# Four more PSUM banks for batch 0's projections, shift rows behind the products, and another order of TensorE's waits

## The chip, the cores and the metric

One core of one Trainium2 chip runs the whole program. The metric is the device time of one execution in microseconds (us), the median of three runs. TensorE multiplies matrices, VectorE (DVE), ScalarE (ACT) and GpSimd (POOL) compute on what it leaves in PSUM or on SBUF, and SyncE (SP) issues the DMAs. Every engine works off a list of instructions of its own, in order; between engines there are only semaphores.

## What is computed

Four layers work on x (4 batches, 256 tokens, 128 features). Cut to what matters here, the first is

```python
h = layernorm(x) * (1 + scale) + shift              # scale, shift from the condition
q, k, v = split(h @ W_qkv)                          # 16 heads of 64
p = softmax(q @ k.T * 64 ** -0.5)                   # 256 x 256 per head
x = x + gate * (p @ v @ W_out + b_out)
x = x + gate2 * (gelu(h2 @ W1 + b1) @ W2 + b2)      # h2: the same norm, other scale and shift
```

Layer 1 is a small graph attention (20 keys, edge masks), layers 2 and 3 are attentions with 16 heads of 8 (layer 3 causal). All are computed for each batch, one layer after another.

## The kernel before, in words

**The order of the work.** A planner (`schedule`) lays out 422 steps ahead of the build. In each step some phases take a tick: heavy ones, which are `gv(b)` (the projections of layer 0: eight blocks G of q and k, two heads each, then four blocks V) and `attention(layer, b)`, and light ones (norm, project, mlp, layer 1, and so on). Each engine walks the same plan (`walk`) and emits its own part of each tick. TensorE, ScalarE and VectorE have their own order inside a step: TensorE does the heavy phases first, the others the light ones first. Attention of a batch begins two ticks after its `gv` and runs beside it; it takes two ticks for each of its steps i.

**One head of attention.** In layer 0, heads go in pairs. `score_pair` (L1464) multiplies a pair's scores into two PSUM banks, VectorE takes the negative row maxima from them (L1124). After four heads it splits the maxima into a high and a low bf16 part (L1149, L1151) and TensorE turns them (`shift_rows`, L1475) into another of these banks, from which ScalarE copies them as `mT` (L908). `turned_pair` (L1512, L1517) multiplies the scores again, transposed, with the shift added by a second small product, ScalarE takes the exponential (L920) into one of three `pt` slots, POOL adds the two halves (L706), and `values` (L1541, L1552) multiplies the probabilities with V and sums them. Pair scores come at even i, their transposed form six steps later (`ST_LAG`), the products of a pair at odd i eight steps later (`PV_LAG`); the shift rows of a group of four heads come at i = 3, 7, 11 and 15, in the first of the two ticks of the step.

**The PSUM banks.** Of eight banks, 0 and 1 (`S_BANK`) serve in turn, in the order of `S_PLAN`, for all of: the turned weights W of the first step (L1377), the blocks G (L1415) and V (L1425), the scores s and the shift rows mT. Whoever writes waits until the last user but one has been read (`wait_s_bank_free`): G by VectorE (L1100), and V half by ScalarE (L894), half by VectorE (L1109). Banks 2 and 3 (`ST_BANK`) hold transposed scores, 4 and 5 (`O_BANK`) the products, 6 and 7 (`W_BANK`) the light phases. In batch 0, banks 2 to 5 stand empty until the first `turned_pair`, but for the first modulation product (L1368), which uses bank 2.

**Waits on TensorE.** An instruction carries one wait itself; it is the one that is written first in the source. The others stand in separate wait instructions ahead of it, two in each.

Of the kernel before, what the change touches and what calls it, by code (L numbers as in the profile page):

```python
# [17 lines left out]
NT = T // 128  # L18
# [269 lines left out]
def s_plan():  # L288

    plan = []  # L290

    def gv(b):
        plan.extend(("W", n) for n in range(W_PARTS if b == 0 else 0))
        for n in range(H // 2):
            plan.append(("G", n, b))
            yield
        for t in range(NT):
            for name in ("V by act", "V by dve"):
                plan.append((name, t, b))
                yield  # L300

    def attention(*a):
        for i in range(STEPS):
            plan.extend(("s", U_BASE[a] + h) for h in score_heads(a[0], i))
            g = mT_step(a[0], i)
            if g is not None and a[0] == 0:
                plan.append(("mT", G_BASE[a] + g))
            yield
            if g is not None and a[0] != 0:
                plan.append(("mT", G_BASE[a] + g))  # L310
            yield

    walk(dict(gv=gv, attention=attention))
    return plan


S_PLAN = s_plan()
S_BANK_OF = {key: n % 2 for n, key in enumerate(S_PLAN)}


def o_at(layer, i):
# [62 lines left out]
def cond_seq_kernel(nc, x_t, adj, w0, wqk0, w1, w2, w3, wp2, wproj3, vecs, rows, out_t):  # L384
    with ExitStack() as ctx:
# [200 lines left out]
        def s_bank(*key):  # L586
            return psum[:, S_BANK + S_BANK_OF[key], :]

        def wait_s_bank_free(pe, *key):

            at = S_PLAN.index(key)
            if at >= 2:
                kind, n, *b = S_PLAN[at - 2]
                if kind == "W":
                    pe.wait_ge((w_by_act, w_by_dve)[n % 2], n // 2 + 1)
                    return
                reader, of_batch = {"s": (max_done, 0), "mT": (mT_ready, 0), "G": (g_ready, H // 2),
                                    "V by act": (v_by_act, NT), "V by dve": (v_by_dve, NT)}[kind]
                pe.wait_ge(reader, n + 1 + (of_batch * b[0] if b else 0))

        def w_heads(n):

# [5 lines left out]
        with nc.Block() as block:  # L608
# [400 lines left out]
            def _(dve):  # L1009
# [17 lines left out]
                def first_mods():  # L1027

                    dve.wait_ge(mods_full, 1)
                    setup(nc.vector.tensor_tensor(raw[:, 0:6, :], psum[:, 2, 0:6 * B].rearrange("p (c b) -> p c b", b=B),  # L1030
                                                  col(0, "mods", 0, 6).unsqueeze(2).broadcast_to([128, 6, B]), ALU.add))
                    for base, sc, sh, gate, bias in ((SC0A, 1, 0, 2, "b_out0"), (SC0B, 4, 3, 5, "b2_0")):
                        nc.vector.tensor_scalar(mods_all[:, base, :], raw[:, sc, :], 1.0, None, ALU.add)
                        nc.vector.tensor_copy(mods_all[:, base + 1, :], raw[:, sh, :])
                        nc.vector.tensor_copy(mods_all[:, base + 2, :], raw[:, gate, :])
                        setup(nc.vector.tensor_scalar(mods_all[:, base + 3, :], raw[:, gate, :], col(0, bias), None, ALU.mult))
                    nc.vector.tensor_scalar(bq1s[:], col(0, "bq1", 0, 2), float(DH) ** -0.5, None, ALU.mult)
                    nc.vector.tensor_tensor(bout1[:], col(0, "bout1", 0), col(0, "bout1", 1), ALU.add).then_inc(mods_ready, 1)
# [316 lines left out]
            def _(pe):  # L1355
# [5 lines left out]
                def first_mods():  # L1361

                    pe.wait_ge(mod_in, 16)
                    pe.wait_ge(vec_in, 16)
                    pe.wait_ge(silu_ready, 1)
                    for c in range(6):
                        at = W0_AT["mod"][0] + D * c
                        ins = nc.tensor.matmul(psum[:, 2, B * c:B * c + B], w0s[:, at:at + D], silu[:, 0, :],  # L1368
                                               start=True, stop=True)
                    ins.then_inc(mods_full, 1)  # L1370

# [8 lines left out]
                def norm(name, b):  # L1380
                    n = NORMS.index(("norm", name, b))
                    if x_before(("norm", name, b)):
                        pe.wait_ge(x_ready, x_before(("norm", name, b)))
                    else:
                        pe.wait_ge(x_loaded[b], 16)
                    key = ("tok", name, b)
                    wait_free(pe, key)
                    for t in range(NT):
                        ins = nc.tensor.transpose(bank(key)[:, t * 128:(t + 1) * 128], xT[:, b, t * 128:(t + 1) * 128],
                                                  ident[:])  # L1390
                    done(ins, key)
                    if (name, b) == ("0a", 0):
                        first_mods()
                        for part in range(W_PARTS - 1):
                            turn_weights(part)
                    for _ in range(FM_TICK):
                        yield
                    key = ("fm", name, b)
                    wait_free(pe, key)
                    pe.wait_ge(xn_ready, NT * (n + 1))  # L1400
                    for t in range(NT):
                        ins = nc.tensor.transpose(bank(key)[:, t * 128:(t + 1) * 128], xn[:, t, :], ident[:])  # L1402
                    done(ins, key)
                    yield

                def gv(b):
                    if b == 0:
                        turn_weights(W_PARTS - 1)
                    pe.wait_ge(h_ready, h_after("0a", b))
                    for n in range(H // 2):  # L1410
                        if b == 0 and n % 2 == 0:
                            pe.wait_ge((w_by_act, w_by_dve)[n // 2 % 2], n // 4 + 1)
                        wait_s_bank_free(pe, "G", n, b)
# [15 lines left out]
                def attention(layer, b):  # L1429
# [25 lines left out]

                    def score_pair(pair):

                        pe.wait_ge(gb_ready, H // 2 * b + pair[0] // 2 + 1)
                        for h in pair:
                            wait_s_bank_free(pe, "s", u_base + h)  # L1460
                        for q in range(NT):
                            for h in pair:
                                half = slice(DH0 * (h % 2), DH0 * (h % 2 + 1))
# [4 lines left out]
                                    ins.then_inc(s_full, 1)  # L1468

                    def shift_rows(g):  # L1470
                        wait_s_bank_free(pe, "mT", g_base + g)
                        pe.wait_ge(m2_ready, g_base + g + 1)
                        dst = s_bank("mT", g_base + g)[:, 0:T // 2].bitcast(BF16)
                        for q in range(NT):
                            ins = nc.tensor.transpose(dst[:, q * 128:(q + 1) * 128], m2[:, (g_base + g) % 2, q, :],  # L1475
                                                      identb[:])
                        ins.then_inc(mT_full, 1)

                    def scores_t(h):
# [1 line left out]
                        u = u_base + h  # L1481
                        g, j = g_base + h // GH, h % GH
                        bk = psum[:, ST_BANK + u % 2, :]
                        pe.wait_ge(pt_ready, u - 1)
                        if j == 0:
                            pe.wait_ge(mT_spread, g - FIRST_LATE_G + 1)
                        for k in range(NT):
                            lhs, rhs = stacks[:, b % ROOMS, 1, h, k * 128:(k + 1) * 128], stacks[:, b % ROOMS, 0, h]
                            q0 = k * 128 if layer == 3 else 0
# [7 lines left out]
                    def turned_pair(pair):  # L1497
# [7 lines left out]
                            pe.wait_ge(mT_ready, g + 1)  # L1505
                        if u == 0:
                            pe.wait_ge(more_consts, 1)
                            pe.wait_ge(mods_ready, 1)
                        for k in range(NT):
                            for h in pair:  # L1510
                                half = slice(DH0 * (h % 2), DH0 * (h % 2 + 1))
# [10 lines left out]
                    def values(heads):  # L1522

                        m = 128 // hpo
                        q0 = 128 if layer == 3 else 0
                        if heads[0] == 0 and layer == 0:
                            pe.wait_ge(v_by_act, NT * (b + 1))
                            pe.wait_ge(v_by_dve, NT * (b + 1))
# [3 lines left out]
                        bk = psum[:, O_BANK + o % 2, :]  # L1532
                        if heads[0] % hpo == 0 and o >= 2:
                            pe.wait_ge(o_done, o - 1)
                        pe.wait_ge(pt_ready, u_base + heads[-1] + 1)
                        for k in range(NT):
                            for h in heads:
                                at = m * (h % hpo)
# [20 lines left out]
                    for i in range(STEPS):  # L1559
# [5 lines left out]
                        elif heads:  # L1565
                            scores(i)
                        g = mT_step(layer, i)
                        if g is not None and layer == 0:
                            shift_rows(g)
                        yield  # L1570
                        if g is not None and layer != 0:
                            shift_rows(g)
# [5 lines left out]
                        n = PV_GROUP[layer]  # L1578
                        if 0 <= i - PV_LAG < H and (i - PV_LAG) % n == n - 1:
                            values(range(i - PV_LAG - n + 1, i - PV_LAG + 1))  # L1580
                        yield

                def late_mods():
# [56 lines left out]
                def layer1(b):  # L1640
# [41 lines left out]
                    for tick in range(L1_TICKS):  # L1682
# [22 lines left out]
                        if tick in L1_TURN:  # L1705
                            w = L1_TURN.index(tick)
                            key = ("wT", w, b)
                            wait_free(pe, key)
                            pe.wait_ge(wgt_ready, first + w + 1)
                            for c in range(4):  # L1710
                                ins = nc.tensor.transpose(bank(key)[:, c * 128:(c + 1) * 128],
                                                          wgt[:, w % 2, 4 * c:4 * c + 4, :].rearrange(
# [82 lines left out]
```

## Time and profile before

| | us |
|---|---|
| device time, median of 3 runs | 497.58 (495.26 to 500.75) |
| profiled execution, first to last instruction (span) | 493.2 |
| TensorE busy | 409.7 (83%) |
| VectorE busy | 310.3 (63%) |
| ScalarE busy | 280.2 (57%) |
| POOL busy | 175.7 (36%) |

The profile shows one execution. Its span leaves out what lies ahead of the first instruction and behind the last; its own device time isn't listed apart, so the median stands 4.4 us above the span. A busy share is a mean over stages that have different limits.

### The profile page before, as it was taken

How to read it: one execution, taken by the hardware profiler on the slowest of the kernel's cores; microseconds unless marked ns; L12 is line 12 of the kernel's file. 1: busy time of each engine (PE TensorE's matmuls, PEld its weight loads, DVE VectorE, ACT ScalarE, POOL GpSimd, SP SyncE). 2: the span in 40 equal slices, each digit the busy share in tenths (PEclk: the TensorE clock that was granted, in tenths of full speed). 3: DMA queues.
4: the chain of work that ended last, by engine and by line, in shares of the span. 5: the costliest groups of instructions: out<-in, count | busy, mean ns of one | idle time of the engine just before them, and what ended most of it. 6: DMA issues, size and time to landing. Idle time of an engine off the chain costs nothing. (4 is left out here: it accounts for less than half of the span.)

```text
span 493.2 us, 9361 instructions
## 1 busy us (share of the span) xinstructions
PE 409.7 (83%) x3196; PEld 260.5 (53%) x3196; DVE 310.3 (63%) x846; ACT 280.2 (57%) x596; POOL 175.7 (36%) x226
## 2 busy tenths in 40 slices
PE   6767888899889998889978788787788888899965
PEld 5424453556446554455646455345355666666644
DVE  3756686754674456826575766867698877676621
ACT  2333454384454755436745775456667575877754
POOL 7503211231362422775378222723242322321210
PEclk9999899999999999999998989879899999999997
DMA  5960113000000000120013030001232313310000
GB/s 153 314 62 0 24 16 47 2 0 1 0 1 2 1 1 17 41 73 2 1 36 89 8 105 24 1 1 47 82 88 81 92 36 101 80 56 11 3 12 11
DMA packets 35007, 21.25 MB, mean 43 GB/s; under 512 B 22928, under 2 KB 31504, under 8 KB 34704
## 3 DMA queue, kind: packets, MB, share of 16 engines
q1 hardware_dynamic: 34960, 20.65, 16.3%
q8 instruction: 26, 0.43, 0.4%
q14 instruction: 21, 0.17, 0.1%
HBM read 16.97 MB, written 3.67 MB: 42 GB/s over the span
## 5 line engine op out<-in xcount | busy, mean ns | idle before, releaser
L920 ACT ACTIVATE pt<-psum 128x512 f32<-128x512 f32 (+1 forms) x192 | 106.1, 558 | 94.4 <-PE psum L1517 46.8
L1124 DVE TENSOR_REDUCE negm<-psum 128x2 f32<-128x512 f32 x128 | 84.5, 683 | 37.9 <-PE psum L1446 23.7
L706 POOL TENSOR_TENSOR pairsum<-pt 128x256 f32<-128x256 f32 x64 | 46.8, 732 | 141.2 <-ACT pt L920 137.7
L717 POOL COPY big<-mT 32x1024 bf16<-32x1024 bf16 x32 | 33.2, 1038 | 118.3 <-ACT mT L912 117.9
L1492 PE MATMUL psum<-big 128*128 128x256 bf16 (+1 forms) x256 | 50.4, 266 | 4.8 <-POOL big L717 3.7
L1121 DVE TENSOR_REDUCE negm<-psum 128x3 f32<-128x384 f32 x64 | 34.8, 554 | 15.2 <-PE psum L1452 14.5
L1512 PE MATMUL psum<-big 64*128 64x256 f32 x256 | 39.7, 401 | 2.5 <-ACT pt L920 2.4
L1165 DVE TENSOR_TENSOR oT<-psum,rden 128x256 f32<-128x256 f32 x64 | 26.5, 415 | 18.4 <-ACT rden L936 17.8
L1541 PE MATMUL psum<-pt,room 128*64 128x256 f32 x256 | 35.6, 400 | 0.0
L1415 PE MATMUL psum<-hT,pt 128*128 128x256 f32 x128 | 33.0, 393 | 1.4 <-DVE negm L1124 1.3
L1541 PE MATMUL psum<-pt,vpad 128*32 128x256 f32 (+1 forms) x512 | 32.6, 374 | 1.6 <-DVE oT L1165 1.6
L1044 DVE SCALAR_TENSOR_TENSOR xT<-psum,mods_all,xb 128x256 f32<-128x256 f32 x20 | 9.7, 483 | 37.3 <-PE psum L1612 18.7
L1100 DVE COPY big<-psum 128x512 f32<-128x512 f32 x32 | 22.0, 688 | 17.6 <-PE psum L1415 17.3
L1492 PEld LDWEIGHTS psum<-big 128*128 128x128 bf16 x256 | 24.1, 100 | 14.4 <-ACT pt L920 5.4
L1446 PE MATMUL psum<-big 72*128 72x256 bf16 x128 | 26.4, 290 | 3.3 <-DMA big<-scratch 1.8
L792 POOL TENSOR_SCALAR xb<-xT,mods_all 128x256 f32<-128x256 f32 x24 | 22.3, 930 | 17.8 <-DVE xT L1044 16.5
L1450 PE MATMUL psum<-big 72*128 72x128 bf16 (+1 forms) x128 | 25.3, 249 | 3.5 <-DVE negm L1121 3.2
L1415 PEld LDWEIGHTS psum<-hT,pt 128*128 128x128 f32 x128 | 22.6, 189 | 9.5 <-issue 5.1
L1512 PEld LDWEIGHTS psum<-big 64*128 64x128 f32 x256 | 19.8, 190 | 13.1 <-ACT pt L920 5.8
L888 ACT CAST room<-big 128x512 bf16<-128x512 f32 x32 | 19.2, 612 | 11.6 <-DVE big L1100 11.5
L936 ACT ACTIVATE rden<-rden,zero 128x256 f32<-128x256 f32 x48 | 24.4, 508 | 1.6
L1452 PE MATMUL psum<-mask_qk,identb 128*128 128x128 bf16 x128 | 25.0, 220 | 0.0
(184 smaller groups left out, 858.5 us busy)
## 6 DMA issues: line engine op xcount, KB each, us to landing
big<-scratch SPq DMA_DIRECT2D x96, 96.0 KB
scratch<-room SPq DMA_DIRECT2D x48, 64.0 KB, 2.0
adj_s<-adj SPq DMA_DIRECT2D x16, 110.0 KB, 3.9
w0s<-w SPq DMA_DIRECT2D x1, 1536.0 KB, 7.1
w3s<-w SPq DMA_DIRECT2D x1, 1088.0 KB, 10.5
room<-wqk SPq DMA_DIRECT2D x8, 128.0 KB, 3.5
xT<-x_t SPq DMA_DIRECT2D x4, 128.0 KB, 2.1
w1s<-w SPq DMA_DIRECT2D x1, 512.0 KB, 8.4
```

What stands on the lines that cost most here:

```text
L706: nc.gpsimd.tensor_tensor(pairsum[:, u % SUM_RING, :], pt[:, pt_slot(u), 0:T], pt[:, pt_slot(u), T:2 * T], ALU.add).then_inc(pairsum_ready, 1)
L717: nc.gpsimd.tensor_copy(stacks[SHIFT_ROW:128, b % ROOMS, 0, GH * g:GH * (g + 1), :], mT[SHIFT_ROW:128, at % 2, :].unsqueeze(1).broadcast_t ...
L920: nc.scalar.activation(pt[:, pt_slot(u), 0:width], psum[:, ST_BANK + u % 2, 0:width], ACT.Exp, scale=EXP_SCALE[layer]).then_inc(pt_ready, 1)
L1121: ins = nc.vector.tensor_reduce(negm[:, g, :, j], bk[:, 0:384].rearrange("p (n k) -> p n k", n=NT + 1), AX_X, ALU.max, negate=True)
L1124: ins = nc.vector.tensor_reduce(negm[:, g, 0:NT, j], bk.rearrange("p (q k) -> p q k", q=NT), AX_X, ALU.max, negate=True)
L1165: nc.vector.tensor_tensor(oT[:, b % ROOMS, c, :], psum[:, O_BANK + o % 2, 0:T], rden[:, o % 2, :], ALU.mult).then_inc(o_done, 1)
L1415: ins = nc.tensor.matmul(s_bank("G", n, b)[:, s * T:(s + 1) * T], wqk0t[:, s, 128 * n:128 * (n + 1)], hT0[:, b % H_ROOMS], start=True, sto ...
L1446: ins = nc.tensor.matmul(bk[:, q * T:(q + 1) * T], lhs, keys, start=True, stop=True)
L1450: nc.tensor.matmul(bk[:, at:at + (q + 1) * 128], lhs, keys[:, 0:(q + 1) * 128], start=True, stop=False)
L1492: ins = nc.tensor.matmul(dst, lhs, rhs[:, q0:T], start=True, stop=(layer == 2))
L1512: nc.tensor.matmul(psum[:, ST_BANK + h % 2, k * T:(k + 1) * T], qk0[half, b % ROOMS, h // 2, 1, k * 128:(k + 1) * 128], qk0[half, b % ROOM ...
L1541: ins = nc.tensor.matmul(bk[at:at + m, qk:T], lhs, pt[:, pt_slot(u_base + h), k * T:(k + 1) * T - qk], start=(k == 0), stop=(k == NT - 1))
```

## The change

The blocks W, G and V of batch 0 get banks 2 to 5 in turn; banks 0 and 1 are left to scores and shift rows in that batch. The first `turned_pair` and the first two `values`, which take over those banks, wait until the last of the blocks in them has been read, and the first modulation product moves to bank 7. In layer 0 the shift rows move from the first tick of their step to the end of the second, behind `turned_pair` and `values`. In several places TensorE's waits are written in another order, so that another one rides on the instruction itself.

```diff
@@ s_plan @@
             g = mT_step(a[0], i)
-            if g is not None and a[0] == 0:
+            yield
+            if g is not None:
                 plan.append(("mT", G_BASE[a] + g))
             yield
-            if g is not None and a[0] != 0:
-                plan.append(("mT", G_BASE[a] + g))
-            yield
...
-S_BANK_OF = {key: n % 2 for n, key in enumerate(S_PLAN)}
+FIRST_BANKS = (2, 3, 4, 5)
+def first_use(key):
+    return key[0] == "W" or (key[0] in ("G", "V by act", "V by dve") and key[2] == 0)
+def s_banks():
+    of, before, last, n = {}, {}, {}, [0, 0]
+    for key in S_PLAN:
+        early = first_use(key)
+        bk = FIRST_BANKS[n[1] % len(FIRST_BANKS)] if early else n[0] % 2
+        n[early] += 1
+        of[key], before[key], last[bk] = bk, last.get(bk), key
+    return of, before, {bk: next((key for key in S_PLAN[::-1] if of[key] == bk), None) for bk in FIRST_BANKS}
+S_BANK_OF, S_BANK_BEFORE, FIRST_BANK_LAST = s_banks()
@@ wait_s_bank_free: waits for the reader of S_BANK_BEFORE[key], by wait_s_read @@
...
@@ first_mods, on DVE and PE: psum[:, 2, ...] becomes psum[:, 7, ...] @@
...
@@ norm, on PE @@
+                    pe.wait_ge(xn_ready, NT * (n + 1))
                     wait_free(pe, key)
-                    pe.wait_ge(xn_ready, NT * (n + 1))
@@ score_pair @@
+                        for h in pair[::-1]:
+                            wait_s_bank_free(pe, "s", u_base + h)
                         pe.wait_ge(gb_ready, H // 2 * b + pair[0] // 2 + 1)
-                        for h in pair:
-                            wait_s_bank_free(pe, "s", u_base + h)
@@ shift_rows @@
+                        pe.wait_ge(m2_ready, g_base + g + 1)
                         wait_s_bank_free(pe, "mT", g_base + g)
-                        pe.wait_ge(m2_ready, g_base + g + 1)
@@ scores_t @@
-                        pe.wait_ge(pt_ready, u - 1)
                         if j == 0:
                             pe.wait_ge(mT_spread, g - FIRST_LATE_G + 1)
+                        pe.wait_ge(pt_ready, u - 1)
@@ turned_pair @@
                         if u == 0:
                             pe.wait_ge(more_consts, 1)
-                            pe.wait_ge(mods_ready, 1)
+                            for bk in range(ST_BANK, O_BANK):
+                                wait_s_read(pe, FIRST_BANK_LAST[bk])
@@ values @@
+                        pe.wait_ge(pt_ready, u_base + heads[-1] + 1)
                         if heads[0] == 0 and layer == 0:
...
                         if heads[0] % hpo == 0 and o >= 2:
                             pe.wait_ge(o_done, o - 1)
-                        pe.wait_ge(pt_ready, u_base + heads[-1] + 1)
+                        elif heads[0] % hpo == 0:
+                            wait_s_read(pe, FIRST_BANK_LAST[O_BANK + o])
@@ attention, on PE @@
                         g = mT_step(layer, i)
-                        if g is not None and layer == 0:
-                            shift_rows(g)
                         yield
                         if g is not None and layer != 0:
                             shift_rows(g)
...
                             values(range(i - PV_LAG - n + 1, i - PV_LAG + 1))
+                        if g is not None and layer == 0:
+                            shift_rows(g)
                         yield
@@ layer1, on PE @@
+                            pe.wait_ge(wgt_ready, first + w + 1)
                             wait_free(pe, key)
-                            pe.wait_ge(wgt_ready, first + w + 1)
```

In `gv` on TensorE the wait for `h_ready` moves inside the loop, to the first block; it stays the first wait of that block. The other engines' lists don't change, but for the bank that the first modulation is read from.

## Rows read from the trace of the kernel before

**Rows 1.** The head of the page.
```profile
span 493.2 us, 9361 instructions
```

**Rows 2.** Busy time by stretch: bounds, length, five engines, clock, DMA share, GB/s.
```profile
12.00:36.00 24.00, 16.84 (x82) 9.39 (x81) 15.99 (x37) 8.55 (x18) 7.01 (x8) 1.00 0.82 197
59.00:262.00 203.00, 178.55 (x1233) 108.52 (x1230) 121.35 (x288) 108.53 (x225) 82.99 (x108) 1.00 0.09 17
...
49.47:52.88 3.41, 3.21 (x20) 1.44 (x18) 1.49 (x3) 0.60 (x1) 0.73 (x1) 0.50 0.03 7
```

**Rows 3.** Timeline of batch 0's projections: start, length, engine, work, idle before.
```profile
11.42 0.43 SPq L625 DMA_DIRECT2D w0s<-w  x1
...
13.11 0.69 DVE L1100 COPY big<-psum 128x512 f32<-128x512 f32 x1 [0.16 <-PE psum L1415]
...
13.83 0.62 ACT L888 CAST room<-big 128x512 bf16<-128x512 f32 x1 [1.95 <-DVE big L1100]
...
15.14 0.39 PE L1464 MATMUL psum<-room 64*128 64x256 bf16 x4 [0.99 <-DVE big L1100]
...
15.55 1.29 DVE L1124 TENSOR_REDUCE negm<-psum 128x2 f32<-128x512 f32 x2 [0.56 <-PE psum L1464]
...
22.77 1.96 PE L1415 MATMUL psum<-hT,pt 128*128 128x256 f32 x8 [0.49 <-DVE negm L1124]
...
23.98 1.49 DVE L1100 COPY big<-psum 128x512 f32<-128x512 f32 x2 [0.34 <-PE psum L1415]
...
25.38 0.49 DVE L1057 BATCH_NORM_STATS2 stats<-psum 128x6 f32<-128x128 f32 x2
...
26.75 0.59 ACT L894 COPY room<-psum 128x512 f32<-128x512 f32 x1 [0.63 <-PE psum L1425]
27.23 0.38 ACT L908 COPY mT<-psum 128x256 bf16<-128x256 bf16 x1
27.49 0.31 ACT L860 ACTIVATE lnv<-mv,eps 128x2 f32<-128x2 f32 x1
...
28.07 0.73 DVE L1069 TENSOR_SCALAR xn<-psum,mv,rstd 128x128 f32<-128x128 f32 x2 [1.99 <-ACT rstd L863]
...
34.37 0.70 PE L1512 MATMUL psum<-big 64*128 64x256 f32 x4
...
35.70 0.17 DVE L1151 TENSOR_TENSOR m<-negm,m 128x16 bf16<-128x16 f32 x1
...
36.02 0.27 PE L1475 MATMUL psum<-identb,m 128*128 128x128 bf16 x2 [0.29 <-DVE m L1151]
```

**Rows 4.** DMA issues: size, median us from issue to landing.
```profile
w0s<-w SPq DMA_DIRECT2D x1, 1536.0 KB, 7.1
```

**Rows 5.** Timeline of batch 0's attention, around i = 11 and i = 15.
```profile
48.49 0.27 PE L1475 MATMUL psum<-identb,m 128*128 128x128 bf16 x2 [3.19 <-DVE m L1151]
48.69 1.27 PE L1541 MATMUL psum<-pt,room 128*64 128x256 f32 x8
...
50.90 0.60 ACT L920 ACTIVATE pt<-psum 128x512 f32<-128x512 f32 x1 [1.73 <-PE psum L1552]
...
57.72 0.27 PE L1475 MATMUL psum<-identb,m 128*128 128x128 bf16 x2 [0.65 <-DVE m L1151]
```

**Rows 6.** Timeline of batch 1, the second block V.
```profile
77.47 1.12 PE L1425 MATMUL psum<-w0s,hT 128*128 128x512 f32 x2 [0.95 <-ACT mT L908]
```

**Rows 7.** Who waited for whom: us in total, times, longest.
```profile
ACT pt L920 <- PE psum L1552: 27.2, 24, 3.7
...
PE psum L1711 <- POOL wgt L775: 9.6, 6, 4.1
PE psum L1475 <- DVE m L1151: 9.2, 14, 3.2
...
PE psum L1464 <- DVE big L1100: 7.7, 8, 1.1
...
PE psum L1492 <- POOL big L717: 3.7, 8, 1.2
```

More of the change, by code:

```diff
@@ L587, in s_bank, with wait_s_read @@
             return psum[:, S_BANK + S_BANK_OF[key], :]
-        def wait_s_bank_free(pe, *key):
[L591 to L599, printed above, removed]
+        def wait_s_read(pe, key):
+            kind, n, *b = key
+            if kind == "W":
+                pe.wait_ge((w_by_act, w_by_dve)[n % 2], n // 2 + 1)
+                return
+            reader, of_batch = {"s": (max_done, 0), "mT": (mT_ready, 0), "G": (g_ready, H // 2),
+                                "V by act": (v_by_act, NT), "V by dve": (v_by_dve, NT)}[kind]
+            pe.wait_ge(reader, n + 1 + (of_batch * b[0] if b else 0))
+        def wait_s_bank_free(pe, *key):
+            if S_BANK_BEFORE[key]:
+                wait_s_read(pe, S_BANK_BEFORE[key])
         def w_heads(n):
@@ L1029, in first_mods @@
                     dve.wait_ge(mods_full, 1)
-                    setup(nc.vector.tensor_tensor(raw[:, 0:6, :], psum[:, 2, 0:6 * B].rearrange("p (c b) -> p c b", b=B),
+                    setup(nc.vector.tensor_tensor(raw[:, 0:6, :], psum[:, 7, 0:6 * B].rearrange("p (c b) -> p c b", b=B),
                                                   col(0, "mods", 0, 6).unsqueeze(2).broadcast_to([128, 6, B]), ALU.add))
@@ L1367, in first_mods @@
                         at = W0_AT["mod"][0] + D * c
-                        ins = nc.tensor.matmul(psum[:, 2, B * c:B * c + B], w0s[:, at:at + D], silu[:, 0, :],
+                        ins = nc.tensor.matmul(psum[:, 7, B * c:B * c + B], w0s[:, at:at + D], silu[:, 0, :],
                                                start=True, stop=True)
@@ L1408, in gv @@
                         turn_weights(W_PARTS - 1)
-                    pe.wait_ge(h_ready, h_after("0a", b))
                     for n in range(H // 2):
+                        if n == 0:
+                            pe.wait_ge(h_ready, h_after("0a", b))
                         if b == 0 and n % 2 == 0:
```

## The prediction, made before the run

> **What bounds the kernel now.** I read the views in this order. First the page's head: the span is 493.2 us [rows 1]. Then the busy time by stretch, because a mean over the whole says nothing about one stage: in the long middle of layer 0, from 59 to 262 us, TensorE is busy 178.6 of 203 us, 88% [rows 2]. There TensorE is the limit, and what takes time off its list shortens the program. From 12 to 36 us, while batch 0's projections are made, it is busy only 16.8 of 24 us and VectorE only 16.0, so 7.2 us are lost on TensorE with no engine full [rows 2]: they wait for each other in turn. The timeline says why. The first score pair starts at 15.14, after VectorE's copy of the second block G, although its own operand was cast by 13.83 + 0.62 = 14.45; the next block G waits until a maximum has been taken [rows 3]. Two banks serve scores, blocks and shift rows, so every matmul waits for a read that has nothing to do with it. The same shows at 27.66 in batch 0 and at 77.47 in batch 1, where a block V waits 0.95 us for the copy of mT [rows 6]. Third, around 48.49, TensorE stands still for 3.19 us in front of the shift rows, though the products that come next (48.69) need nothing from them [rows 5]. Last, the table of waits: which of TensorE's waits end last, and how often [rows 7].
>
> All later stages hang on TensorE's list and on semaphores, not on the clock of the day, so time won early should reach the end. The one transfer that could pin the early part is the weight block of V: issued at 11.42, landing 7.1 us later, at about 18.6 [rows 3, 4].
>
> **Part A, four more banks in batch 0.** Nothing is added on any engine; waits go away. I lay the unchanged list of VectorE anew. Its copy of block 1 ended at about 15.0, since the score pair started 0.15 behind it. The score pair can now run at 14.5, so the maxima start at 15.05 instead of 15.55. From there to block 7's copy VectorE has two pairs of maxima (2 x 1.29), six copies (6 x 0.70), one normalisation (0.73) and the split of the maxima (two operations of 0.2): 7.9 us, to 23.0. TensorE needs 0.98 us a block (1.96 for two) and keeps ahead: blocks 2 to 5 by 18.7. Before, the last copy ended at 23.98 + 1.49 = 25.47: 2.5 us are won here [rows 3].
>
> What is late next? VectorE's list has the next norm: statistics of 0.49 and about as much again with the aggregate and ScalarE's two small functions (the logarithm at 27.49, the normalisation at 28.07: 0.58 between), so the normalisation starts at 24.3, and V's copy ends at 25.7. ScalarE does those functions, then the cast of block 7 (0.62), V's copy (0.59) and mT's (0.38): 25.9. The next score pair needs mT's bank, so it goes at 25.95 and its maxima are done at 27.7. The last two blocks V (1.12 each, [rows 6]) follow on TensorE to 28.1 and VectorE's copy to 28.8; maxima of heads 6 and 7 to 30.15, split to 30.55. The first transposed pair starts at about 29.1 instead of 34.37, and the second shift rows at 30.65 instead of 36.02 [rows 3]. That is 5.2 us. V's matmuls come at 21 us or later, behind the landing at 18.6. The new waits in the first transposed pair and the first two products are for reads that are over by 25.7 and 28.8, so they hide behind those. The turned weights W lose a wait too; the first block G still waits for the norm, so I count nothing. Bounds: 2.5 us, if all that is won behind block 7 is lost again, and 7.2 us, all of TensorE's idle time there.
>
> **Part B, shift rows behind the products, batch 0.** At i = 11 the split of the maxima comes 0.15 us ahead of the shift rows at 48.49, since VectorE is behind with other work. The products now go first: at most 2.2 us long (48.69 to 50.90, at a clock of 0.50, [rows 2, 5]) they would end by 47.5 (the wait began at 48.49 - 3.19 = 45.30), the shift rows still come at 48.49, the copy of mT ends at about 49.2, and the next exponential, which waited for the products until 50.90, starts then: 1.7 us. At i = 15 the wait of 0.65 us goes the same way. The half clock at 49.47 to 52.88 came after TensorE had stood idle for 3.19 us; with 1.1 to 1.8 us idle instead it may not fall at all, which is worth up to 1.6 us, half of the 3.2 us that TensorE was busy in it [rows 2]. I take 2.5 us in all; bounds 0 and 5.4 (3.19 + 0.65 + 1.6).
>
> **Part C, batches 1 to 3.** There, banks 0 and 1 remain. With the shift rows one tick later, the second block V takes the bank of the first instead of that of mT. ScalarE copies V first (to 27.34 in batch 0's rows) and mT behind it (to 27.61): 0.27 us less [rows 3]. Three batches: 0.8 us; bounds 0 and 3 x 0.95 = 2.9 [rows 6]. Against it stands that mT is now copied behind the products, at i = 7, 11 and 15, nine places. ScalarE's list has mT ahead of the next exponential, so this could come later by shift rows, copy and hand-over, 0.27 + 0.38 + 0.05 = 0.7 us, 6.3 in all. But that exponential already waits for the sums of those products (24 times, 27.2 us, [rows 7]), since only three slots hold its results, and TensorE has the shift rows' own 0.2 us and their wait out of the way by then. I count nothing, and keep 0 and -6.3 as bounds.
>
> **Part D, order of waits.** A wait that ends last costs different amounts by where it stands. The shift rows waited for the split in a separate instruction: it ended at 35.87, they started at 36.02, 0.15 us later. The block V at 27.66 carries its wait itself: mT's copy ended at 27.61, 0.05 us [rows 3]. So 0.09 us goes wherever the late wait moves onto the instruction: score pairs (8), shift rows (14), layer 1's transposes (6), transposed scores behind POOL (8), 36 times, 3.3 us [rows 7]. About ten of these lie where A and B rework the order anyway, which leaves 2.4; some of it will only lengthen the next wait. I take 1.5, with bounds of 0 and 3.3. In `values` the wait for the bank becomes a separate one, worth -0.1 where it is last. The wait of the norm's second transpose is for the same semaphore twice, so nothing moves.
>
> **The sum.** 5.2 + 2.5 + 0.8 + 1.5 = 10.0 us. The span goes from 493.2 to 483.2. The median stands 4.4 us above the span, so I add as much: 487.6 us.
>
> **Rivals.**
>
> *The front becomes VectorE's and ScalarE's, and only the first part of A is kept.* For it: behind block 7 each step goes VectorE, ScalarE, TensorE in turn. Against: ScalarE is busy 8.6 of 24 us. A is then 2.5 and the time 497.6 - 7.3 = 490.3.
>
> *The extra banks do nothing.* VectorE reads in a fixed order; if that alone sets the pace, A is the 0.5 us of the first maxima, and the time is 497.6 - 5.3 = 492.3. Against it: VectorE stood idle for 8 of the 24 us [rows 2].
>
> *Slower: the shift rows are late.* If the loop of scores, maxima, split, shift rows, mT, next score pair, and not TensorE's list, sets the pace of layer 0, then each of the nine places of C loses the whole length of the products ahead, at most 2.2 us [rows 5]: 19.8 us, against 7.5 from A, C and D. The time would be 509.9. It decides from the fourth place that loses it whole. Against it: TensorE is 88% busy in this stretch, which no such loop would allow.
>
> *The clock falls.* If short waits between blocks make the granted clock drop in the front, its 16.8 busy us there take longer; at half clock for half of it, 8.4 us, the time is 487.6 + 8.4 = 496.0. Against it: the clock there is 1.00, at 70% busy, and the change makes the stretch denser [rows 2]. The Trainium skill, in "TensorE: Matmul & The Clock Gate", section "A second HAM failure mode: psum-queue depth-cycling", says that cycling through PSUM banks left TensorE idle for short moments between groups of matmuls, and that its clock went back and forth for that. By that rule the new rotation would bring this case about; the trace, which holds 1.00 with two banks in rotation and longer waits, does not agree.
>
> **How the numbers follow.** Chances: forecast 0.64, front half kept 0.15, banks do nothing 0.07, late shift rows 0.07, clock 0.07. Runs of this kernel lie 495.3 to 500.8, so about 1% (492.6) is what a measurement can tell. Below it lie nearly all of the forecast (0.61), two thirds of the second case and half of the third: 0.75. Above 502.6 lies only the fourth, 0.07; 0.18 is left. The forecast's own range, by half of each part, is 484 to 492; with the second and third cases and a part of the fifth, 484 to 495.
>
> **What would show it.** Right: the first transposed pair (L1512) near 29 us; the wait before L1475 at i = 11 in batch 0 below 1.9 us and the products ahead of it; clock 1.00 near 45; the second V of batch 1 waiting on L894, not on L908; starts 0.05 us, not 0.15, behind the last wait at L1464, L1475, L1492 and L1711. Wrong: transposed pairs that begin at 32 or later (A), exponentials in batches 1 to 3 that wait behind mT's copy with TensorE idle ahead of L1512 (C), or drops of the clock that the profile before lacks.

## The result, and the profile after

Four runs after: median 484.44 us (483.14 to 487.04); four runs before: 499.16 us (495.26 to 501.51). The ratio is 0.973, with a 95% interval of 0.968 to 0.978. The profiled execution after took 484.69 us. Its head, and the stretches of [rows 2] again (bounds, length, busy PE, PEld, DVE, ACT, POOL, granted clock, DMA share, GB/s):

```profile
span 482.9 us, 9360 instructions
```
```profile
12.00:36.00 24.00, 21.00 (x130) 13.24 (x128) 17.56 (x43) 12.20 (x26) 10.56 (x13) 1.00 0.80 194
59.00:262.00 203.00, 182.30 (x1274) 111.37 (x1277) 119.56 (x287) 109.88 (x228) 89.66 (x114) 0.98 0.08 20
```

From 12 to 36 us TensorE is busy 21.0 us instead of 16.8, since the attention of batch 0 now begins inside this stretch. The span is 10.3 us shorter [rows 1]. Only 1.8 us lie around it (484.69 - 482.9).

The front of batch 0, all engines, to be laid beside [rows 3]:

```profile
12.71 1.13 PE L1436 MATMUL psum<-hT,pt 128*128 128x256 f32 x4 [0.22 <-ACT hT L900]
...
15.28 0.39 PE L1485 MATMUL psum<-room 64*128 64x256 bf16 x4 [0.35 <-ACT room L908]
...
15.60 3.72 PE L1436 MATMUL psum<-hT,pt 128*128 128x256 f32 x16
15.70 1.29 DVE L1144 TENSOR_REDUCE negm<-psum 128x2 f32<-128x512 f32 x2
...
21.58 1.28 DVE L1120 COPY big<-psum 128x512 f32<-128x512 f32 x2
...
23.42 0.58 ACT L914 COPY room<-psum 128x512 f32<-128x512 f32 x1
...
23.90 0.37 ACT L928 COPY mT<-psum 128x256 bf16<-128x256 bf16 x1
24.16 0.30 ACT L880 ACTIVATE lnv<-mv,eps 128x2 f32<-128x2 f32 x1
24.33 0.39 PE L1485 MATMUL psum<-room 64*128 64x256 bf16 x4 [0.48 <-ACT mT L928]
...
28.01 0.70 PE L1534 MATMUL psum<-big 64*128 64x256 f32 x4
...
29.34 0.17 DVE L1171 TENSOR_TENSOR m<-negm,m 128x16 bf16<-128x16 f32 x1
29.39 0.60 ACT L940 ACTIVATE pt<-psum 128x512 f32<-128x512 f32 x1 [1.94 <-PE psum L1539]
...
29.58 0.28 PE L1496 MATMUL psum<-identb,m 128*128 128x128 bf16 x2 [0.21 <-DVE m L1171]
```

What to see: the first score pair now waits for the cast of its own operand (L908) and for nothing else; behind it TensorE goes straight on with four blocks G (3.72 us), where before it waited 0.86 us for a maximum and took 4.25; the first transposed pair comes at 28.01 instead of 34.37. The shift rows start 0.07 behind the end of the split (29.34 + 0.17 = 29.51), not 0.15. For this and the sums below, four rows of before: the first block G, the four blocks behind the first score pair, the first exponential, and the first block V of batch 1:

```profile
11.98 0.87 PE L1415 MATMUL psum<-hT,pt 128*128 128x256 f32 x3
```
```profile
16.39 4.25 PE L1415 MATMUL psum<-hT,pt 128*128 128x256 f32 x16 [0.86 <-DVE negm L1124]
```
```profile
35.76 0.60 ACT L920 ACTIVATE pt<-psum 128x512 f32<-128x512 f32 x1 [2.13 <-PE psum L1517]
```
```profile
75.39 1.12 PE L1425 MATMUL psum<-w0s,hT 128*128 128x512 f32 x2
```

So 23.8 us from the first G to the first exponential have become 16.7. Then i = 11 in batch 0, TensorE and ScalarE of the timeline, to be laid beside [rows 5]; the busy time of the stretch behind it; and the second block V of batch 1 beside [rows 6]:

```profile
42.04 0.28 PE L1496 MATMUL psum<-identb,m 128*128 128x128 bf16 x2 [1.65 <-DVE m L1171]
...
42.63 0.60 ACT L940 ACTIVATE pt<-psum 128x512 f32<-128x512 f32 x1
...
42.79 0.61 PE L1485 MATMUL psum<-room 64*128 64x256 bf16 x4 [0.47 <-ACT mT L928]
```
```profile
42.60:46.00 3.40, 3.21 (x18) 1.78 (x20) 2.83 (x6) 0.81 (x3) 0.72 (x1) 0.50 0.03 7
```
```profile
66.57 1.13 PE L1446 MATMUL psum<-w0s,hT 128*128 128x512 f32 x2
67.53 0.28 PE L1496 MATMUL psum<-identb,m 128*128 128x128 bf16 x2
68.37 1.13 PE L1446 MATMUL psum<-w0s,hT 128*128 128x512 f32 x2 [0.57 <-ACT room L914]
```

The wait before the shift rows is 1.65 us instead of 3.19, but the half clock (granted clock 0.50, which is 1.2 of 2.4 GHz) comes all the same. A new wait of 0.47 us stands behind it: the next score pair now waits for the copy of mT. The table of waits shows the same beside [rows 7]:

```profile
PE psum L1735 <- POOL wgt L795: 8.3, 5, 4.0
PE psum L1485 <- DVE big L1120: 5.3, 6, 1.1
PE psum L1496 <- DVE m L1171: 5.2, 8, 1.7
...
PE psum L1485 <- ACT mT L928: 4.3, 8, 1.2
...
PE psum L1513 <- POOL big L737: 2.4, 5, 1.1
```

### The profile page after: what moved, and what is told of

It reads as the page before. It is cut to its first block and busy times, and to the rows that moved or that the text cites. A ratio compares the mean times of both kernels' runs of the same rounds, so it can differ in the third digit from the quotient of the medians.

```text
span 482.9 us, 9360 instructions
## 1 busy us (share of the span) xinstructions
PE 407.6 (84%) x3196; PEld 259.9 (54%) x3196; DVE 309.7 (64%) x846; ACT 279.8 (58%) x596; POOL 175.6 (36%) x226
## 5 line engine op out<-in xcount | busy, mean ns | idle before, releaser
L1120 DVE COPY big<-psum 128x512 f32<-128x512 f32 x32 | 21.7, 686 | 15.7 <-PE psum L1436 15.6
L1565 PEld LDWEIGHTS psum<-pt,room 128*64 128x64 f32 x256 | 15.9, 139 | 15.8 <-issue 10.8
```

Of the source, the lines that this page charges most:

```text
L1565: ins = nc.tensor.matmul(bk[at:at + m, qk:T], lhs, pt[:, pt_slot(u_base + h), k * T:(k + 1) * T - qk], start=(k == 0), stop=(k == NT - 1))
```

## The experiments

Twelve kernels ran, on four chips; each is compared with runs of the kernel before on its own chip, whose median was 498.92 (runs 1 to 4), 496.80 (5 to 8), 496.96 (9 to 11) and 500.64 us (12).

**1 to 4. Each part alone, and all but the banks.** The edits are the hunks of the diff shown: `s_banks` with its waits and bank 7 (1); `s_plan` and the place of `shift_rows` (2); the order of the waits (3); the second and the third together (4).

> The kernel before with the four extra banks for batch 0 alone; shift rows and waits stay as they were. Theory (the parts add up, and what the front wins early reaches the end): the first exponential of batch 0 starts at about 29.5 us instead of 35.76, the wait of about 3 us at i = 11 stays, and the time falls by 6 us (5 to 7), about 1.2%. Rival (only the part up to block 7 is kept, or later stages take it back): 2.5 us or less. Rival (banks do nothing without the shift rows' move, because V and the second score pair still hang on mT): under 1 us.

> The kernel before with the shift rows of layer 0 behind the products and nothing else. Theory: 0.5 us in the front (block V no longer waits for mT), 1.5 to 2.5 us at i = 11 and 15 of batch 0, 0.3 us a batch at the V blocks of batches 1 to 3: 3 to 4 us in all, 0.7%. Rival (shift rows come too late in batches 1 to 3, nine places with 0.5 us each in front of the next score pair): the gain is eaten, 0 to 1 us. Slower rival: 5 us and more above before.

> The kernel before with the other order of waits alone. Theory: each late wait that moves onto the instruction starts it 0.05 us behind the release instead of 0.15, 36 to 42 times, 3.3 to 3.8 us at most; a part lengthens the next wait, so 1.5 to 2.5 us, 0.4%. Rival (all of it is taken up by the next wait, since the engine that is waited for sets the pace): under 0.5 us, no change to be seen in the time though the starts move from 0.15 to 0.05.

> The changed kernel without the extra banks: shift rows and waits as in the change, W, G and V of batch 0 in banks 0 and 1. Theory: the changed kernel's gain less the 6 us of the banks, so 4 to 5 us below before, 0.9%. Rival (parts overlap, the banks matter little once the shift rows are moved): 8 us and more below before.

Measured: banks alone 489.11 us, ratio 0.979 [0.974, 0.984]; shift rows alone 493.04, 0.986 [0.979, 0.993]; waits alone 494.07, 0.992 [0.988, 0.996]; shift rows and waits 489.33, 0.980 [0.975, 0.985]. The parts add up only roughly by their medians: 9.8 + 5.9 + 4.9 = 20.5 us, more than the 14.7 of the whole, each uncertain by 2 to 3.5 us. Finer are the stretches of layer 0 in the timelines, where the engines do the same to 0.1 us from run to run unless the clock falls. Worked out from the starts of the blocks G and of the exponentials, in us:

| from, to | before | banks | shift | waits | shift, waits | after |
|---|---|---|---|---|---|---|
| first G, first exponential | 23.77 | 16.78 | (26.38) | 23.50 | (25.15) | 16.68 |
| fourth exponential, first G of batch 1 | 18.24 | 18.37 | 16.52 | 18.08 | 14.91 | 16.19 |
| first G of batch 1, of batch 2 | 52.96 | 52.96 | 52.20 | 52.62 | 51.93 | 51.93 |
| first G of batch 2, of batch 3 | 59.92 | 59.88 | 59.21 | 59.60 | 58.94 | 58.93 |
| first G of batch 3, last exponential of layer 0 | 82.58 | 82.55 | 82.01 | 82.14 | 81.66 | 81.64 |

Every part wins where it was made to win. The banks win 7.0 us in the front and nothing later (0.13 us at most, either way). The shift rows win 1.7 us in batch 0 and 0.76 + 0.71 + 0.57 = 2.0 us in batches 1 to 3. The waits win 0.3 us in the front, 0.2 in batch 0 and 0.34 + 0.32 + 0.44 = 1.1 us in the batches. The numbers in brackets hold a half clock, so what the shift rows do in the front isn't measured; nor is, but for the medians (489.33 and 484.44 us, not run side by side), what the banks add once the shift rows are moved. In run 2 it is this half clock, in the front:

```profile
30.00:43.70 13.70, 11.42 (x44) 5.41 (x44) 6.23 (x15) 3.17 (x8) 2.32 (x3) 0.50 0.23 22
```

Beside what was expected: in run 1 the first exponential comes at 29.26 and the wait at i = 11 stays (3.19 us), as its theory had it, and the front's 7.0 us are the upper end of its range. In runs 2 and 3 the timelines give 3.7 us (without the front) and 1.6, both within the theory's range; the medians give more than any of the three theories. By its median run 4 lies 9.6 us below before, where the rival had put it; the timelines behind the front give 6.3 us (3.3 in batch 0 and 2.9 in the others), and 1.3 of these only because the clock stays up at i = 11.

**5. The kernel before, with its front filled.** Throwaway products where TensorE stands still in batch 0's projections, to see whether the sparse front costs the clock.

```diff
+                def fill(n=320):
+                    nc.tensor.matmul(psum[:, 4, 0:n], ident[:], w0s[:, 0:n], start=True, stop=True)
...
+                            if b == 0 and (t, n) != (0, 0):
+                                fill()
...
+                        if b == 0 and pair[0] in (2, 4, 6):
+                            fill()
```

> The kernel before, with nothing of the change; added are throwaway fp32 products of 320 columns (about 0.6 us each) into bank 4, ahead of the blocks V 2 to 4 and of the score pairs 2, 4 and 6 of batch 0, where TensorE stands still. They give no result that is used. Theory (batch 0's projections in the kernel before are sparse enough that in part of the runs TensorE loses its clock there, and that makes the runs of 499 to 502 us; the four banks take that away, which is why the median gained more than the span): none of these runs above 499 us, the median some 2 to 3 us below that of the kernel before. Rival (those runs have another cause): the spread is that of the kernel before, the median within 1 us of it, or above it by what the products cost (up to 4 us).

Measured: 496.43 us (494.42 to 498.19, 12 runs), ratio 0.999 [0.996, 1.002]. No run is above 499 us, as the theory said; but on this chip only 3 of 17 runs of the kernel before are, so twelve without one say little, and the median is 0.4 us below, not 2 to 3, as the rival said. What is on record of the clock: of 52 runs of the kernel before on the four chips, 12 have a mean granted clock of 0.959 or less, from 2 of 17 on this chip to 5 of 11 on that of run 12; their median is 501.9 us, against 496.9 for the other 40. None of the 12 filled runs has one below 0.966, and none of the 48 runs of kernels whose blocks have banks of their own (after, 1 and 6 to 12) one below 0.961. But of the 18 runs of kernels 2 to 4, whose blocks share two banks as before, only one is that low (0.955, run 2), and none of the ten of run 3, whose front is within 0.3 us of that of before. So a low clock costs some 5 us, and it goes with the shared banks by these counts; that the sparse front is its cause, and that filling the front prevents it, isn't shown. A mean over a run doesn't say where the clock fell: the profile of run 2 shows it in the front, and that of run 4 has 3.4 us of half clock there. The filling took 0.6 us itself (24.35 us from the first G to the first exponential).

**6. Shift rows between the products and their sums.**

```diff
-                    def values(heads):
+                    def values(heads, g=None):
...
+                        if g is not None:
+                            shift_rows(g)
                         pe.wait_ge(pairsum_ready, u_base + heads[-1] + 1)
...
```

> The kernel after, with the shift rows of i = 7, 11 and 15 put between the products with V and the sums of them, not behind both. Theory (behind the products, mT's copy comes too late for the next score pair, which waits 0.46 to 0.52 us for its bank at i = 11, four places of the profile): those waits shrink to under 0.1 us and the time falls by 1 to 2 us from 484.4. Rival (the wait only takes the place of one that comes next, and the exponentials set the pace there): 484.4 within 0.7 us.

Measured: 484.67 us (480.7 to 487.23), ratio 0.973 [0.969, 0.978]. The theory fell.

```profile
PE psum L1496 <- DVE m L1171: 5.6, 8, 2.1
...
PE psum L1485 <- ACT mT L928: 2.9, 5, 1.2
```
```profile
42.33 0.28 PE L1496 MATMUL psum<-identb,m 128*128 128x128 bf16 x2 [2.09 <-DVE m L1171]
42.54 0.81 PE L1578 MATMUL psum<-pairsum,ones 128*64 128x256 f32 x4
```

Three waits for mT's bank did go (8 to 5 times, 1.4 us), yet layer 0 took 1.2 us longer than after, from the third exponential to the last. The sums now stand behind the wait for the split (2.09 us), and the next exponential needs the sums, not mT: it starts at 43.44 (42.63 after), 0.5 us later once the start, 0.28 us later in this run, is taken off. To be late with mT for 0.5 us is the cheaper of the two.

**7. In batches 1 to 3 only the first shift rows moved.** `shift_rows` goes back to the first tick where `b > 0 and g > 0`.

> The kernel after, but in batches 1 to 3 only the shift rows of i = 3 stand behind the products; those of i = 7, 11 and 15 go in the first tick again, as in the kernel before. Batch 0 is as after. Theory (in batches 1 to 3 the gain of 0.7 us a batch comes from the stretch of the blocks V, as the prediction had it, and the nine later places cost nothing): 484.4 within 1 us. Rival (the gain comes from the nine later places, where TensorE no longer waits ahead of products that are ready): 2 us more, 486.4 or above. If these places cost something, as the waits of 0.5 us for mT's bank suggest: 1 us less, 483.4.

Measured: 485.15 us (483.7 to 485.77), ratio 0.974 [0.970, 0.978]. From the first G of batch 1 to the last exponential it needs 192.62 us, after 192.50. The nine later places are worth 0.12 us in all; so nearly all of the 2 us comes from i = 3, where the blocks V stand.

**8, 10, 11. Long waits kept busy.** Throwaway products ahead of layer 1's first turned weights, which wait for POOL: of batch 3 (8), of batch 2 (10), of both (11). In these three the late wait of all turned weights stands in a separate instruction again, as before.

```diff
-                            pe.wait_ge(wgt_ready, first + w + 1)
                             wait_free(pe, key)
+                            if b == 2 and w == 0:
+                                for _ in range(4):
+                                    nc.tensor.matmul(bank(key)[:, 0:320], ident[:], w1s[:, 0:320], start=True, stop=True)
+                            pe.wait_ge(wgt_ready, first + w + 1)
```

> The kernel after, with four throwaway fp32 products of 320 columns (0.7 us each) in layer 1 of batch 3, in the bank that its first turned weights overwrite, during the wait of 3.96 us for POOL at 244.65; their result isn't used. Theory (a long wait of TensorE costs twice: itself, and the half clock that follows, here 247.4 to 254.3, in which TensorE is busy some 5.4 us): the half clock behind this wait is gone and the time falls by 1.5 to 3 us from 484.4. Rival (what follows waits for POOL and ScalarE, not for TensorE, or the clock falls elsewhere instead): 484.4 within 1 us.

> The kernel after, with the four throwaway products (2.3 us in all) in layer 1 of batch 2, ahead of its first turned weights: that is the wait of 3.96 us for POOL at 244.65 (the products of batch 3 stood at 304.87, in another wait). Their result isn't used. Theory (the half clock of 247.4 to 254.3 comes of this wait): it is gone, and the exponentials behind it come 2 to 3 us earlier against those ahead of it. Rival (the clock falls all the same, or POOL and ScalarE set the pace behind it): within 0.7 us there.

> The kernel after, with the throwaway products in layer 1 of batch 2 and of batch 3; their result isn't used. Theory (both half clocks, at 247.4 and at 308.9, come of the waits ahead of them): both are gone, and the time is 480 to 482. Rival (the clock falls at other places instead, as in the run with those of batch 3 alone): 483.6, as that one, or above.

Measured: 483.57 us, ratio 0.971 [0.967, 0.975] (8); 482.49, 0.970 [0.966, 0.974] (10); 481.88, 0.969 [0.965, 0.973] (11). Run 8 missed its aim: the wait at 244.65 belongs to batch 2, so it says nothing of its theory. Run 10 hits it. After, and run 10, the wait and the stretch behind it:

```profile
248.61 1.12 PE L1735 MATMUL psum<-ident,wgt 128*128 128x128 f32 x4 [3.96 <-POOL wgt L795]
```
```profile
247.40:254.20 6.80, 5.59 (x25) 3.49 (x26) 4.66 (x12) 2.81 (x6) 6.36 (x9) 0.50 0.19 67
```
```profile
245.47 2.42 PE L1735 MATMUL psum<-w1s,ident 128*128 128x320 f32 x8 [0.20 <-DVE room L1320]
249.24 0.65 PE L1738 MATMUL psum<-ident,wgt 128*128 128x128 f32 x4 [1.35 <-POOL wgt L795]
```
```profile
247.40:254.20 6.80, 5.27 (x38) 3.39 (x36) 5.45 (x13) 4.49 (x10) 6.36 (x9) 1.00 0.18 58
```

The clock stays at its upper level when the wait is filled, so the half clock did come of the wait: in all eleven profiles that leave this wait empty (3.94 to 4.05 us) a half clock begins in it or within 1.1 us behind it, in none of the three that fill it (10, 11 and 12). But the gain doesn't last. Against those ahead of the wait, the next exponential behind it (250.24 after) comes 0.1 us earlier, the two that follow 2.6 and 2.3, as the theory had it, the fourth 1.0, and from the fifth on, at 261 us, it is 0.5, as the rival had it. What eats it, the rows suggest: POOL is busy 6.36 of 6.80 us in both, and in run 10 TensorE soon waits for POOL again:

```profile
257.79 0.63 PE L1738 MATMUL psum<-ident,wgt 128*128 128x128 f32 x4 [1.07 <-POOL wgt L795]
```

In run 11 the half clock at 308.9 is gone too and the time is that of the theory. But as the rival had it, the clock falls elsewhere: anew from 270.7 to 274.1, and from 294.6 to 301.4 and 335.6 to 342.4, for 6.8 us each where after has 3.4. The intervals of all three ratios overlap that of the kernel after, so none is shown to be faster than it.

**9. Two banks in place of four.** `FIRST_BANKS = (2, 3)`; the first products then have no earlier user to wait for.

> The kernel after, with two banks (2 and 3) in place of four for the blocks W, G and V of batch 0; scores and shift rows keep banks 0 and 1. Theory (what is won in the front is that blocks no longer wait for reads of scores and shift rows; how many banks they have among themselves matters little, since VectorE's copies set their pace): from the first block G to the first exponential 16.7 us, as after, within 0.5 us, and the time 484.4 within 1 us. Rival (the blocks need the depth, because VectorE copies them in bursts between the maxima): the stretch is 18 us or longer, halfway back to the 23.8 of before, and the time 486 or above.

Measured: 483.69 us (482.27 to 486.17), ratio 0.973 [0.969, 0.977].

```profile
15.92 4.42 PE L1436 MATMUL psum<-hT,pt 128*128 128x256 f32 x16
...
23.43 1.10 PE L1446 MATMUL psum<-w0s,hT 128*128 128x512 f32 x2 [0.45 <-DVE big L1120]
...
27.26 1.12 PE L1446 MATMUL psum<-w0s,hT 128*128 128x512 f32 x2 [0.33 <-DVE room L1129]
```

From the first G to the first exponential it takes 18.05 us: of the 7.1 us, 5.7 come from the separation of blocks and scores and 1.4 from depth (four banks in place of two). Up to 0.3 of the 5.7 may belong to the order of the waits (run 3), which run 9 has too. So the rival was right on the stretch, if only just (halfway back would be 20.2), and the theory on the time. In the profiled execution the clock made up for the stretch: there is no half clock at i = 11. The wait there is 1.65 us, as after, and the stretch behind it takes 14.90 us, as in run 4, instead of 16.19.

**12. Four waits kept busy.** Runs 10 and 11's products, with the late wait left on the instruction, and the same in two more places.

```diff
+                        if g_base + g == 2:
+                            wait_s_bank_free(pe, "mT", 2)
+                            for _ in range(2):
+                                nc.tensor.matmul(s_bank("mT", 2)[:, 0:320], ident[:], w0s[:, 0:320], start=True, stop=True)
                         pe.wait_ge(m2_ready, g_base + g + 1)
...
+                    if u_base == 112:
+                        wait_s_bank_free(pe, "s", u_base)
+                        for _ in range(3):
+                            nc.tensor.matmul(s_bank("s", u_base)[:, 0:320], ident[:], w1s[:, 0:320], start=True, stop=True)
```

> The kernel after, with throwaway products in four waits: two ahead of the shift rows of i = 11 in batch 0 (wait of 1.65 us), four ahead of the first turned weights of layer 1 in batch 2 and of batch 3 (here the late wait still rides on the instruction, as after), three ahead of the first scores that wait for a DMA at 339.19 (3.05 us). None of their results is used. Theory (behind a wait of more than about 1.6 us the half clock comes in most runs and costs 1.3 us or more; that wait filled, it stays away): no half clock at 42 to 46, near 248 and near 340, and the time 479 to 481. Rival (the fall of the clock moves to the next short waits): 482, as with two places filled, or above.

Measured: 480.74 us (479.10 to 486.31), ratio 0.964 [0.957, 0.970]. It is the lowest median of all, 3.7 us under that of the kernel after, but the intervals of the two touch, so better than after isn't shown.

```profile
42.00:46.00 4.00, 2.79 (x20) 1.77 (x22) 3.43 (x8) 0.87 (x2) 0.73 (x1) 1.00 0.00 0
340.00:346.00 6.00, 5.16 (x38) 3.09 (x38) 3.56 (x11) 2.07 (x5) 0.00 (x0) 0.72 0.32 94
247.00:254.00 7.00, 5.48 (x39) 3.58 (x38) 5.45 (x13) 4.58 (x11) 6.56 (x9) 1.00 0.18 55
```

At 42 to 46 and behind 247 the clock is at its upper level, as expected. For 42 to 46 this shows little: of seven profiles that leave the same wait of 1.65 us empty, four have the half clock behind it (after, 7, 8 and 10) and three don't (4, 9 and 11). How long a wait must be for it, these runs don't show. Near 340 it fell in spite of the products, perhaps because 2.01 us of the wait for the DMA were left.

## Why the prediction was right or wrong

The direction and the parts were right, and the order of their sizes but for C and D; the time after is 3.2 us under the predicted 487.6, at the lower edge of the range. By its steps:

- **Part A, 5.2 us predicted, 7.0 measured** (banks alone, first G to first exponential); mis-sized in two terms. VectorE's list from the first maxima to block 7's copy was put at 7.9 us; it took 22.86 - 15.70 = 7.2, since the six copies took 3.7 us from start to start, not 4.2 (two in a row need 1.28), and the rest of the list 0.25 us less. And behind block 7 the prediction set ScalarE's two functions of the norm ahead of the cast, V's copy and mT's; in fact they come last (24.16, behind mT's copy of 23.90). So the third score pair, the one that needs mT's bank, started at 24.33 and not at 25.95, and from block 7's copy to the first transposed pair it took 5.15 us, not 6.1. The error lay in the order inside a step: a light phase's second tick stands behind the heavy ones. The rows of before show it ([rows 3]: mT's copy at 27.23, the logarithm at 27.49).
- **Part B, 2.5 predicted, 2.05 measured.** The wait fell to 1.65 us, within the 1.1 to 1.8 that the prediction gave, and the products went ahead. The prediction took 2.5 without saying how much of it was the clock's; after, the clock fell again, and the next score pair now waits 0.47 us for mT's copy. Where the clock stayed up (runs 4, 9 and 11, with the same wait) the stretch won 1.3 us more.
- **Part C, 0.8 predicted, 2.0 measured**, the worst ratio. The mechanism was right: the second block V waits for V's copy (L914). From the first V to the second it is 68.37 - 66.57 = 1.80 us, before 77.47 - 75.39 = 2.08: the 0.27 us of the forecast. Left out was that the shift rows' own 0.21 us now lie inside that wait instead of ahead of the products. That makes 0.5 of the 0.6 to 0.8 us a batch; the rest isn't traced. The nine other places cost nothing, as said (run 7), though their waits for mT's bank were not foreseen.
- **Part D, 1.5 predicted, 0.3 + 0.2 + 1.1 = 1.6 measured in layer 0.** Behind the last wait the shift rows, score pairs and turned weights now start 0.055 to 0.058 us later, before 0.145. Of the 14 places behind layer 0 no gain can be seen: from the start of layer 0's last exponential to the end of the span it takes 239.5 us after and 238.4 before, but the fourteen profiles range from 237.2 to 241.0. The prediction took the smaller of the two distances from this row of before:

```profile
27.66 1.12 PE L1425 MATMUL psum<-w0s,hT 128*128 128x512 f32 x2 [0.95 <-ACT mT L908]
```

- **The sum**: 7.09 + 2.05 + 1.03 + 0.99 + 0.94 = 12.1 us are won in the timeline; 0.7 went because the first block G began later (12.71, before 11.98), 1.1 behind layer 0. Both lie within what one profile differs from the next: in the fourteen, the first G begins between 11.80 and 13.22 us, and at 12.50 to 12.68 in runs 2 to 5, which lack the banks. That leaves the 10.3 of the spans, where 10.0 was predicted: two errors of opposite sign, so that it came so near is in part luck.
- **From span to median, 4.4 us added, 1.5 measured** (484.44 - 482.9); this is nearly all of the 3.2 us by which the time was missed. Only 1.8 us lie around the span of the profiled execution after. If as much lies around that of before, it took 495.0 us and was one of the fastest: of the 52 later runs 4 are below 495.1. The prediction took the distance between this execution and the median for time around the span. The median won 14.7 us, more than the spans, because the spans set that fast execution against an ordinary one, and because 499.16 is the median of four runs; that of the 52 is 497.2. The runs with a low clock shift it little: without them it is 496.9.
- **The rivals.** "Banks do nothing", "front half kept" and "late shift rows" fell by the table. "The clock falls" did not come: the clock listed from 12 to 36 us is 1.00 after, as before. The Trainium skill ("TensorE: Matmul & The Clock Gate", section "A second HAM failure mode: psum-queue depth-cycling") tells of a kernel in which cycling through PSUM banks went with short idle moments and a clock that went back and forth. These runs don't show this of the new rotation: with two or four banks of their own for the blocks no run's mean clock was below 0.961 (48 runs), with two shared ones 13 of 70 were at 0.959 or less.

## What to carry to other kernels

Give producers with different readers banks of their own before you give them more banks: of 7.1 us, 5.7 came from the separation and 1.4 from depth. When you lay an engine's list anew by hand, read the order of its instructions from the trace, since one step set wrongly was worth a microsecond. Before you add to a span what lies around it, see that both are of one execution. Put the wait that ends last on the instruction itself; and put short work that nobody waits for behind work that is ready, but not ahead of what the next engine waits for (run 6).

## What the runs showed of the hardware

- The same wait of some 1.65 us at the same place was followed by half clock in some executions (after, runs 7, 8 and 10) and not in others (runs 4, 9 and 11); it costs 1.3 to 1.7 us when it comes (16.19 us after and 16.55 in run 8, 14.90 in runs 9 and 11). A difference of that size between two profiles says nothing of an edit. The wait of some 4 us for POOL met a half clock in all eleven profiles that left it empty.
- A wait on the instruction ends some 0.056 us ahead of its start, one in a separate instruction 0.146.
- The listed clock says nothing of the start of the program. In run 12's profiled execution (486.31 us, the longest of its six) the products of the first blocks G follow each other 0.43 us apart until between 16.1 and 16.9 us, and 0.22 from then on; in run 4 they are 0.43 apart until 15.7. After, they are 0.22 apart from 12.7 on. Twice the distance is what the half clock gives elsewhere (the first turned weights of batch 2: 1.12 us at 0.50 after, 0.65 at 1.00 in run 10), yet the clock column reads 1.00 there. In run 12 the first exponential came 1.8 us later for it (18.51 us behind the first G, after 16.68), and run 4's 25.15 us hold some of it too.

Run 12, its products and the clock listed for them, then run 4's products:

```profile
12.49 2.07 PE L1436 MATMUL psum<-hT,pt 128*128 128x256 f32 x4
```
```profile
12.00:17.00 5.00, 5.00 (x19) 3.27 (x17) 2.27 (x7) 1.55 (x4) 5.00 (x6) 1.00 0.93 323
```
```profile
12.67 1.91 PE L1413 MATMUL psum<-hT,pt 128*128 128x256 f32 x4
```
